# First iterations of a three-layer interaction network: fp32 tiles read from the staged weights, weight splits moved to GpSimd

**Profiler page.** One profiled execution on the slowest core, in us unless ns is written; L12 is line 12 of the kernel. 1 busy time (PEld: TensorE's weight loads), 2 busy tenths in 40 slices (PEclk: granted clock), 3 DMA queues, 4 the chain that ended last, 5 costly groups with the idle time before them and its releaser, 6 DMA issues. The chain is left out here.

```text
span 584.6 us, 7790 instructions
## 1 busy us (share of the span) xinstructions
PE 563.7 (96%) x2048; PEld 384.5 (66%) x2048; DVE 546.4 (93%) x513; ACT 409.0 (70%) x543; POOL 525.8 (90%) x324
## 2 busy tenths in 40 slices
PE   8788799999999999999999999999999999999986
PEld 3455467666767667676667767676766766666654
DVE  5697899999999999999999999999999999999972
ACT  3468577695867768586776869676786967677662
POOL 1285799999999999999999999999999999999984
PEclk9788999999999999999999999999999999999999
DMA  8982798291946739193764919376481927540001
GB/s 349 419 320 85 284 426 297 89 363 58 334 163 243 259 115 358 40 347 144 263 239 143 355 42 342 123 283 219 169 333 68 341 95 278 206 145 1 1 0 36
DMA packets 20270, 122.40 MB, mean 209 GB/s; under 512 B 2336, under 2 KB 2976, under 8 KB 7840
## 3 DMA queue, kind: packets, MB, share of 16 engines
q1 hardware_dynamic: 20256, 122.24, 55.9%
HBM read 121.70 MB, written 0.52 MB: 209 GB/s over the span
## 5 line engine op out<-in xcount | busy, mean ns | idle before, releaser
L589 POOL TENSOR_TENSOR zl<-z,zh 128x512 fp32r<-128x512 f32 (+1 forms) x288 | 486.7, 1725 | 50.2 <-ACT zh L484 49.7
L685 PE MATMUL acc<-zh,wh 128*128 128x512 f32 x576 | 299.8, 524 | 14.4 <-POOL zl L589 12.9
L484 ACT ACTIVATE zh<-z 128x512 fp32r<-128x512 f32 (+1 forms) x288 | 227.9, 797 | 119.5 <-DVE z L375 103.6
L375 DVE TENSOR_TENSOR z<-xb,h_in 128x1024 f32<-128x1024 f32 x256 | 302.6, 1213 | 5.0 <-issue 4.5
L685 PE MATMUL acc<-zl,wh 128*128 128x512 f32 x560 | 221.8, 396 | 0.0
L685 PE MATMUL acc<-zh,wl 128*128 128x512 f32 x528 | 209.0, 396 | 0.0
L685 PE MATMUL acc<-z,wn 128*128 128x512 f32 x352 | 181.2, 596 | 0.0
L685 PEld LDWEIGHTS acc<-zh,wh 128*128 128x128 f32 x576 | 109.2, 190 | 90.6 <-issue 46.8
L685 PEld LDWEIGHTS acc<-zh,wl 128*128 128x128 f32 x528 | 100.0, 189 | 56.0 <-issue 42.3
L685 PEld LDWEIGHTS acc<-zl,wh 128*128 128x128 f32 x560 | 105.6, 189 | 24.5
L484 ACT ACTIVATE zh<-zv 128x1024 fp32r<-128x1024 f32 x96 | 91.7, 955 | 34.2 <-DVE zv L375 31.9
(11 more groups left out here) (28 smaller groups left out, 58.9 us busy)
## 6 DMA issues: line engine op xcount, KB each, us to landing
xb<-in_x_rows SPq DMA_DIRECT2D x80, 1024.0 KB, 6.1
xr<-in_xr_rows SPq DMA_DIRECT2D x15, 1024.0 KB, 5.4
xr<-in_xr_rows SPq DMA_DIRECT2D x16, 768.0 KB, 4.5
x<-in_x_rows SPq DMA_DIRECT2D x16, 256.0 KB, 3.2
xb<-in_w SPq DMA_DIRECT2D x2, 1280.0 KB, 15.4
xr<-in_xr_rows SPq DMA_DIRECT2D x2, 512.0 KB, 5.1
out<-z SPq DMA_DIRECT2D x1, 512.0 KB, 2.9
xb<-in_w0a SPq DMA_DIRECT2D x1, 448.0 KB, 4.5
```

Of the source, the lines that this page charges most:

```text
L375: dve.tensor_tensor(to, xs[0:rw, t0:t0 + n, :], h[layer][0:rw, :].unsqueeze(1).to_broadcast([rw, n, B]), ALU.mult).then_inc(z_made, 1)
L484: act.activation(zh[0:rw, zh_at(slot):zh_at(slot) + k, :], src, ACT.Copy).then_inc(zh_ready, 1)
L589: pool.tensor_tensor(zl[0:rw, slot, 0:p, :], z[0:rw, slot, 0:p, :], hi.bitcast(F32), ALU.subtract).then_inc(pool_split, 1)
L685: mm = pe.matmul(acc[layer][:], w, zz, start=first and k == order[0] and m == 0, stop=last and k == order[-1] and m == len(terms) - 1)
```

**Old kernel.**

- median of 3 runs: 587.65 us (585.69 to 587.94)
- the profiled execution: 586.57 us, its span 584.6 us
- TensorE busy: 563.7 us (96%)
- VectorE busy: 546.4 us (93%)
- GpSimd busy: 525.8 us (90%)
- ScalarE busy: 409.0 us (70%)
- mean granted TensorE clock: 0.987
- data moved: 122.40 MB

**Reference program.**

```python
h = x
for i, (W, b) in enumerate(zip(Ws, bs)):
    Wr = W.reshape(F0, Fk, L)
    z = jnp.einsum('bfd,bgd->bfgd', x, h)
    cur = jax.nn.relu(jnp.einsum('bfgd,fgl->bld', z, Wr) + b[None, :, None])
    if i != n - 1:
        h = cur[:, :L // 2]
        direct = cur[:, L // 2:]
    else:
        direct = cur
    outs.append(direct)
return jnp.concatenate(outs, axis=1).sum(-1)
```

**Modification.** In iteration -1 all tiles of layer 0 become fp32 matmuls that read the folded weights in `stage`. In iteration 0 the groups of layers 1 and 2 that VectorE would split are fp32 too, and the native tiles read `stage` in place of wn; the groups of GpSimd stay split. All weight splits leave VectorE: GpSimd does those of layers 0 and 1 before iteration 0, and those of layer 2 ahead of the first group of layer 2. ScalarE rounds the weights from `stage` directly, with no copy of layer 2's weights in PSUM. The weights of layer 1 are loaded in two parts between the x loads, the native weights last, and the loads of column 1 into xb[1] wait until `stage` has been read by TensorE too. The warming matmuls become 5 and 3 (they were 8 and 4).

```diff
+def from_stage(i, s):
+    return isinstance(i, int) and (i < 0 or (i == 0 and STEPS[s][0] > 0))
+
+def mix(i, s):
+    layer, g, _ = STEPS[s]
+    v, p, n = MIX[layer][g]
+    if not from_stage(i, s):
+        return v, p, n
+    return (0, p, n + v) if i == 0 else (0, 0, tiles_of(layer, g))
...
-W2_STAGED = [STEP[0, 3], STEP[2, 1], STEP[2, 2], STEP[2, 4], STEP[2, 5]]
-W2_SPLIT = [STEP[2, 0], STEP[2, 2], STEP[2, 3], STEP[2, 5], None]
-W1_EARLY, W1_AFTER = ORDER[0:6], [ORDER[6:8], ORDER[8:10]]
+WIDE = XLOAD * GROUP
+W1_HALVES = [(0, 2 * WIDE), (2 * WIDE, TILES[1])]
+W2_HALVES = [(0, GROUP * TAIL), (GROUP * TAIL, TILES[2])]
+STAGED = WIDE * (B // L)
+def stage_at(layer, t):
+    if layer < 2:
+        return (2 + layer) * TILES[0] + t
+    return 4 * STAGED + t if t < GROUP * TAIL else 3 * STAGED + t - GROUP * TAIL
...
@@ sync
-                        split = 1 if g < TAIL else 2
-                        sp.wait_ge(w_split[split], W_PARTS[split])
+                    if first and q == 0:
+                        sp.wait_ge(w0_native, sum(ly == 0 for ly, _ in NATIVE))
+                        sp.wait_ge(w_split[0], W_PARTS[0])
+                        sp.wait_ge(group_used, groups_over(-1, C_LAST))
+                    elif first and q < 3:
+                        sp.wait_ge(w_split[1], W_PARTS[1])
+                        sp.wait_ge(group_used, groups_over(0, A_LAST))
+                    elif first:
+                        sp.wait_ge(w_split[2], W_PARTS[2])
+                        sp.wait_ge(group_used, groups_over(0, STEP[2, TAIL - 1] if q > 3 else A_LAST))
...
-            load_weights(1, w1, w1n)
             sp.dma_start(bias[:], b).then_inc(bias_in, 16)
-            for q in range(3):
+            load_weights(1, w1, *W1_HALVES[0], w1_in[0])
+            for q in range(2):
                 load_x(0, 0, q)
+            load_weights(1, w1, *W1_HALVES[1], w1_in[1])
+            load_x(0, 0, 2)
             sp.wait_ge(x3_ready, 1)
             load_x3(1)
...
-            load_weights(2, w2, w2n)
+            sp.wait_ge(x3_ready, 2)
+            load_x3(2)
+            for t0, t1 in W2_HALVES:
+                load_weights(2, w2, t0, t1, w2_in)
+            load_native(1, w1n)
+            load_native(2, w2n)
@@ vector
-            dve.wait_ge(w_rounded, 2)
-            split_weights(0, (0, 1))
-            make(-1, first + 1, 1)
-            dve.wait_ge(w_rounded, SPLIT_GROUPS[0])
-            split_weights(0, (2, 3))
-            make(-1, first + 2, 1)
-            make(-1, first + 3, 1)
-            split(-1, first + 3)
-            split_first(W1_EARLY)
+            for s in range(first + 1, first + 4):
+                make(-1, s, 1)
@@ scalar
+                    if number and i == 0 and s == STEP[2, 0]:
+                        act.wait_ge(w2_in, 16 * len(W2_HALVES))
+                        round_weights(2, W2_ORDER)
...
+            act.wait_ge(added01, 1)
+            act.activation(sum01[0:H, :], acc[0][H:L, :], ACT.Relu, bias=bias[H:L, 0:1]).then_inc(acc_read[0], 1)
+            copy_x3(-1, groups_over(-1, C_LAST))
+            for k, (t0, t1) in enumerate(W1_HALVES):
+                act.wait_ge(w1_in[k], 16)
+                round_weights(1, [g for g in ORDER if t0 <= GROUP * g < t1])
             iteration(0)
@@ gpsimd
+                    if number and i == 0 and s == STEP[2, 0]:
+                        split_weights(2, W2_ORDER, SPLIT_GROUPS[0] + SPLIT_GROUPS[1])
                     split_products(i, s)
...
-            for s in steps_of(-1):
-                split_products(-1, s)
+            split_weights(0, range(4), 0)
+            split_weights(1, [g for t0, t1 in W1_HALVES for g in ORDER if t0 <= GROUP * g < t1], SPLIT_GROUPS[0])
             iteration(0)
@@ tensor
+                    if from_stage(i, s) and k >= v + p:
+                        d = Q if (layer, t) == (0, 6) else H if layer and t == HALF else P
+                        terms = [(stage[0:d, stage_at(layer, t), :], z[0:d, slot, k, :])]
...
-            stay_busy(8)
+            stay_busy(5)
             iteration(-1)
-            stay_busy(4)
+            stay_busy(3)
             iteration(0)
```

More of the change, by code:

```diff
@@ L70, in steps_of, with tiles_of, parts_with @@
     return [s for s, (_, _, off) in enumerate(STEPS) if 0 <= i + off < D]
+def tiles_of(layer, g):
+    return min(GROUP, TILES[layer] - GROUP * g)
+def from_stage(i, s):
[6 more added lines that the diff above has]
+    return (0, p, n + v) if i == 0 else (0, 0, tiles_of(layer, g))
+def parts_with(layer, g):
+    order = W2_ORDER if layer == 2 else ORDER
+    return sum(1 + (t == HALF // GROUP) for t in order[:order.index(g) + 1])
 def tally(counts):
@@ L78, in tally @@
         for s in steps_of(i):
-            total += counts(*MIX[STEPS[s][0]][STEPS[s][1]])
+            total += counts(*mix(i, s))
             at[i, s] = total
@@ L103, in zh_at @@
     return slot // 2 * 3 + slot % 2 * 2
-def tiles_of(layer, g):
-    return min(GROUP, TILES[layer] - GROUP * g)
 SPLIT, NATIVE = {}, {}
@@ L118 @@
         _to[_layer, _t] = len(_to)
-W2_STAGED = [STEP[0, 3], STEP[2, 1], STEP[2, 2], STEP[2, 4], STEP[2, 5]]
-W2_SPLIT = [STEP[2, 0], STEP[2, 2], STEP[2, 3], STEP[2, 5], None]
-W1_EARLY, W1_AFTER = ORDER[0:6], [ORDER[6:8], ORDER[8:10]]
 NATIVE_OF = {layer: [t for ly, t in NATIVE if ly == layer] for layer in MIX}
-W_LOADS = 2
 SPLIT_GROUPS = {layer: sum(v + p > 0 for v, p, _ in MIX[layer]) for layer in MIX}
 W_PARTS = {layer: SPLIT_GROUPS[layer] + (layer > 0) for layer in MIX}
[L132 to L143, removed]
+WIDE = XLOAD * GROUP
[6 more added lines that the diff above has]
+    return 4 * STAGED + t if t < GROUP * TAIL else 3 * STAGED + t - GROUP * TAIL
+assert stage_at(1, TILES[1]) <= 3 * STAGED >= stage_at(0, 0) + STAGED
+W2_ORDER = [*ORDER[:TAIL], *ORDER[TAIL:]]
 def pair_rows():
@@ L218, in cin_kernel @@
         stage = xb[1][:].rearrange("p t (a l) -> p (t a) l", l=L)
-        stage_at = {0: 2 * TILES[0], 1: 3 * TILES[0], 2: B // L * (2 * TAIL)}
-        assert stage_at[1] + TILES[1] <= stage_at[2] <= B // L * TILES[1] - TILES[2]
         x_in = [[sem(f"x_in{k}_{g}") for g in range(5)] for k in range(2)]
@@ L226, in cin_kernel @@
         x3_ready = sem("x3_ready")
-        w0_in, w_in = sem("w0_in"), {1: sem("w1_in"), 2: sem("w2_in")}
+        w0_in, w1_in, w2_in, wn_in = sem("w0_in"), [sem(f"w1_in{k}") for k in range(2)], sem("w2_in"), sem("wn_in")
         bias_in, ident_in = sem("bias_in"), sem("ident_in")
@@ L240, in cin_kernel @@
         turned, out_ready, out_done = sem("turned"), sem("out_ready"), sem("out_done")
-        def w2_bank(chunk):
-            return acc[1] if chunk else acc[2]
         block = ctx.enter_context(nc.Block())
@@ L265, in iteration @@
                 first, last = (i == 0, i == D - 2) if isinstance(i, int) else (False, False)
-                if not last:
+                if not (first or last):
                     sp.wait_ge(x3_ready, i + 2)
@@ L270, in iteration @@
                     g = max(XLOAD * q, XLOAD * q + 1, key=ORDER.index)
-                    if first:
-                        split = 1 if g < TAIL else 2
-                        sp.wait_ge(w_split[split], W_PARTS[split])
+                    if first and q == 0:
[8 more added lines that the diff above has]
+                        sp.wait_ge(group_used, groups_over(0, STEP[2, TAIL - 1] if q > 3 else A_LAST))
                     elif g < TAIL:
@@ L283, in iteration, with load_weights, load_native @@
                         load_shifted(i + 2, q)
-            def load_weights(layer, w, w_native):
+            def load_weights(layer, w, t0, t1, landed):
+                at = stage_at(layer, t0)
+                sp.dma_start(stage[:, at:at + t1 - t0, :], w[:, t0:t1, :]).then_inc(landed, 16)
+            def load_native(layer, w_native):
                 at, n = NATIVE[layer, NATIVE_OF[layer][0]], len(NATIVE_OF[layer])
                 assert [NATIVE[layer, t] for t in NATIVE_OF[layer]] == list(range(at, at + n))
-                sp.dma_start(stage[:, stage_at[layer]:stage_at[layer] + TILES[layer], :], w).then_inc(w_in[layer], 16)
-                sp.dma_start(wn[:, at:at + n, :], w_native).then_inc(w_in[layer], 16)
+                sp.dma_start(wn[:, at:at + n, :], w_native).then_inc(wn_in, 16)
             load_x3(0)
@@ L322, in _ @@
         def _(dve):
[L323 to L344, removed]
             def make(i, s, par):
                 layer, g, off = STEPS[s]
-                v, _, _ = MIX[layer][g]
+                v, _, _ = mix(i, s)
                 rw, n, slot = P, tiles_of(layer, g), slot_of(i, s)
@@ L390, in split @@
                                   ALU.subtract).then_inc(vect_split, 1)
[L392 to L399, removed]
             def iteration(i, par):
@@ L404, in iteration @@
                 for s in steps_of(i):
-                    if isinstance(i, int) and i == 0 and s in W2_SPLIT:
-                        split_second(W2_SPLIT.index(s))
```

(95 more changed lines are left out.)

**Predicted.** TensorE has no gap from 80 us on, so only when it stops waiting at the start could change: about 63 us before, 67 to 68 us after. That gave +4 to +5 us, less some overlap: 591.5 us, between 585 and 596 us.

**Effect.** The kernel now needs 0.69% more time.

The changed kernel took 590.8 us (median of 7 runs, 589.54 to 591.9) against 586.69 us before (7 runs, 585.69 to 587.94; the first three of them are those whose median stood at 587.65 us): a ratio of 1.0069, 95% interval 1.0053 to 1.0084. It is slower by 4.1 us. The profiled execution took 590.8 us, its span is 588.9 us (584.6 us before).

What follows compares the result with a forecast made beforehand.

Steps and rivals of the forecast that it cites:

- Layer 0's fp32 tiles bring h near 15 us: Start of the kernel: without layer 0's wait for splits, h_in comes near 15 us instead of 20.8 us.
- Layer 1's weights are rounded only after the second x3 has landed, at 22 us; GpSimd starts its products near 30 us: Before iteration 0: rounding estimated at 22 us from queued bytes at 421 GB/s; GpSimd's products near 30 instead of 27.65 us.
- GpSimd's subtractions cost 0.75 us for 256 columns, 0.47 us for 128, 6.3 us a layer: Weight splits moved to GpSimd: 0.75 us per 256 columns, 0.47 us per 128, 6.3 us for each of layers 1 and 2.
- GpSimd is through with layers 1 and 0 at 47.5 us, with layer 2's weights at 54 us, with its first group at 57 us: GpSimd, from 30 us: 13.6 us for layer 1, 3.7 us for layer 0, then layer 2's weights and first group.
- 9 us of layer 2, and 1 to 2 us for a lowered clock: TensorE, after idling some 8 us: 9 us of layer 2 left, part at a lowered clock costing 1 to 2 us more.
- TensorE is in effect free at 63 us before, at 67 to 68 us after: End of the start phase: TensorE stops waiting at about 63 us before, 67 to 68 us after: +4 to +5 us.
- The way to the other side: Small weight subtractions at half the estimate, clock holding: TensorE free near 60 us, about 584 us; faster by over 0.5%: chance 0.2.

**Why the prediction was right.**

The prediction was 591.5 us: a loss of 4 to 5 us, less some overlap, on a time before of 587.65 us (the median of the three runs then known). Measured were 590.8 us and a loss of 4.1 us on 586.69 us. The direction was right, and so was the chain that TensorE would wait for: weights rounded late, split by GpSimd, and only then the products. Two absolute times were off and cancelled by luck, and the wait in the second half of the chain had been missed.

**The main cause of the outcome** is that GpSimd's weight splits stand ahead of its products and behind ScalarE's rounding of the weights, which the change put too late in two places of one chain. With the two roundings moved ahead of the waits they stood behind, and nothing else changed, the kernel took 579.67 us instead of 590.8 us, while GpSimd still did every weight split. That is 7.0 us under the kernel before. Either move alone gives back more than the 4.1 us lost: 5.4 us for layer 2's rounding, 5.9 us for layer 1's.

The steps of the prediction follow one by one, each in bold as the prediction had it.

**Layer 0's fp32 tiles bring h near 15 us.** Right: h came at 16.01 us instead of 20.82 us. Put alone into the kernel before (with the fewer warming matmuls), this part gave 582.09 us, 4.6 us faster. The rest of the change, with the weights rounded late, eats that and 4.1 us more.

**Layer 1's weights are rounded only after the second x3 has landed, at 22 us; GpSimd starts its products near 30 us.** Right: ScalarE's copy of the second x3 ran at 22.88 us with the rounding behind it, and the products started at 29.92 us. This is the step that turned the 4.8 us won on h into a start 2.3 us later than before. With the rounding ahead of the copy they started at 25.23 us, and the time was 584.87 us.

**GpSimd's subtractions cost 0.75 us for 256 columns, 0.47 us for 128, 6.3 us a layer.** Right: the groups of the kernel after, by shape, in the first 80 us, read 731 and 457 ns, and 6.0 us for a layer from first start to last end.

```profile
L560 POOL TENSOR_TENSOR wl<-xb,wh 128x256 fp32r<-128x256 f32 x10 | 7.3, 731 | 25.3 <-ACT wh L444 25.3
L560 POOL TENSOR_TENSOR wl<-xb,wh 128x128 fp32r<-128x128 f32 x13 | 5.9, 457 | 0.2
```

**GpSimd is through with layers 1 and 0 at 47.5 us, with layer 2's weights at 54 us, with its first group at 57 us.** The first time was near and the other two failed. GpSimd was through at 46.7 us, but then idle for 5.03 us, as ScalarE first waited for TensorE to end layer 1, made h, and rounded the first products. The weights were done at 57.7 us and TensorE restarted at 60.20 us. The prediction priced only the work on GpSimd, and took for granted that its input would be there. It called 6 us of work the cost; the wait in front of it was worth 5.4 us by itself (585.36 us with layer 2's rounding moved ahead of that wait). With that wait gone, the work costs little there: layer 2's first rounded products were ready at about 52.0 us, and GpSimd turned to them at 52.76 us. What would be gained if VectorE did them undisturbed stays open: with layer 2's back on VectorE the kernel took 592.71 us, as VectorE's subtractions then took up to 2.38 us beside GpSimd's and its products fell behind.

**9 us of layer 2, and 1 to 2 us for a lowered clock.** Nearly right: it was 11.4 us, from 60.20 to 71.57 us. The clock took some 2.2 us of them. That is an estimate from the matmuls up to 64.91 us: fp32r matmuls start 0.43 us apart there and 0.23 us apart at the full clock, fp32 ones twice as far in both.

**TensorE is in effect free at 63 us before, at 67 to 68 us after.** Both were too early, by some 3.5 and 4 us. By the traces it was 64.95 us, and in effect about 66.4 us with the wait of 1.47 us that followed, against 71.57 us. The first mark was too early because iteration 0 of the kernel before had been taken to end near 59 us by counting matmuls in windows. The second was too early because the wait of 5.03 us was missed. The two errors are of like size and the same sign, so the difference came out right, and that was luck.

**The way to the other side**, about 584 us if the weight subtractions cost GpSimd half of the estimate and the clock held, did not occur: they cost what was estimated, and the granted clock fell to 0.50 after both holes. A way there did exist: the same subtractions, fed earlier.

**What to carry to other kernels.**

When work moves to another engine, follow its input too. ScalarE did nothing else while its next step waited, so in such a list a step whose input has landed must not stand behind one that waits for a load or for the end of a stage. Losses in one chain add up in full while the chain sets the start, so two orders of ScalarE's steps that each look harmless were worth 5.4 and 5.9 us, and 11.1 us together. And measure the parts of a mixed change one by one: here a part worth 4.6 us was hidden in a result that was 4.1 us slower. A wait to which the profile gives no releaser is worth a look into the kernel: the 4.4 us put down to "issue" were a wait for the same weight splits.

**What the runs showed of the hardware.**

With layer 2's weight splits moved back to VectorE, a VectorE subtraction with both inputs in SBUF did not end while GpSimd ran one of its own: 2.38 us for 256 columns beside a GpSimd instruction of 2.36 us, and in another place 2.33 us for 64 rows of 128 columns, against 0.28 us for 128 columns without GpSimd. The one of 2.38 us and another of 1.12 us both ended 0.28 us after GpSimd's instruction. VectorE's products, with h in PSUM, kept their 1.21 us beside a busy GpSimd. The Trainium skill, GPSIMD Engine Reference, section Key points, says that GpSimd shares its SBUF interfaces with VectorE and that the two contend in instructions with two SBUF inputs; the trace agrees, with the durations above. The kernel before read layer 2's weights from a copy in PSUM, and there its subtractions of 256 columns took 0.42 us on average; two of its subtractions beside a running GpSimd took 0.62 us together.

For the same 1024 columns GpSimd took 2.38 us and VectorE 1.22 us, a ratio of 1.9. The Trainium skill, GPSIMD Engine Reference, section Engine selection, has GpSimd about two times slower with two inputs; the traces agree for large tiles. For 128 columns it was 0.46 against 0.28 us, a ratio of 1.6.
